# Splitting a two-layer model's second feed-forward between two batches, and giving each stream its own PSUM banks

### What is the reference?

```python
# x: (8, 512, 128); every _tlin is x @ w.T * s
def _L0_attn_ref(X, Wq, Wk, Wv, Wc, Ltri):
    KVc = cumsum(einsum('blhd,blhe->blhde', K, V), axis=1)      # 16 heads of 8
    Y = einsum('blhd,blhde->blhe', Q, KVc)
    ...
    return Y @ Wc.T
def _L0_ffn_ref(x, w_gate, w_up, w_down):                       # inner width 352
    h = silu(fp4_linear(x, w_gate)) * fp4_linear(x, w_up)       # both sides quantized in blocks of 16
    return fp4_linear(h, w_down)
def _L1_attn_ref(x, w_attn, w_proj): ...                        # rotary, window of 64, softmax, 16 heads
def _L1_ffn_ref(x, w1_w, w1_s, w2_w, w2_s, h1_w, h1_s, h2_w, h2_s, w3_w, w3_s):
    h = silu(_tlin(x, w1_w, w1_s)) * _tlin(x, w2_w, w2_s)       # 128 -> 512
    h = gelu(_tlin(h, h1_w, h1_s))                              # 512 -> 512
    h = gelu(_tlin(h, h2_w, h2_s))                              # 512 -> 512
    return _tlin(h, w3_w, w3_s)                                 # 512 -> 128
x = layernorm(x + L0_attn(x)); x = layernorm(x + L0_ffn(x))
x = layernorm(x + L1_attn(x)); x = layernorm(x + L1_ffn(x))
```

### Which lines change?

- Stream `c` ends after blocks 0 and 1 of the second hidden layer. Blocks 2 and 3 (`d_hidden`), the output matmuls (`d_out`) and the last norm form a fourth stream `d`, run in the next body for the batch before, in pieces between the attention steps. The first body (no `d`), the body of the last batch (no `a`) and a body of `d` alone are written out; six bodies are in the loop.
- Every hidden block is cut in two halves of six matmuls, and `a_scores`, `a_state`, `a_y`, `a_proj` and the quantization of the hidden activations are cut too, so that pieces of other streams stand between them.
- PSUM banks: two for `a`, two for `c` and `d`, four for `b` (with one of `a` and one of `c` lent to its sums). Where `a_gate` and `c_gate` had two pairs of banks each, they have one pair, and a step waits for the readers of the step before.
- `a_turn` and the first part of `a_proj` stand ahead of `b_turn` instead of behind it.
- The scale of the last layer is folded into its weights once. The turned keys `kx_w` are written half by DVE and half by ACT, from two banks, for which PE turns the keys twice. `act_warm` is a one-column activation of Silu, Exp or Gelu ahead of the first real one. `hid4_q` loses its padding, so the last block of `a_turnh` and `a_down` is 96 deep.

```diff
-        hid4_q = sb("hid4_q", [P, NT, I4P])
+        hid4_q = sb("hid4_q", [P, NT, I4])
...
         hn, hg = (hh_nat[:, 1, :, :].rearrange("p k n -> p (k n)")[:, k * 2 * I4:(k + 1) * 2 * I4] for k in range(2))
-        hid2_f = quarter(0).rearrange("p (k n) -> p k n", k=NK)
+        hid2_own = sb("hid2_own", [P, 2, L])
+        hid2_f = [hid2_own[:, k, :] for k in range(2)] + [
+            hid4_q[:, :, :].rearrange("p t n -> p (t n)")[:, k * L:(k + 1) * L] for k in range(2)]
+        act_warm = sb("act_warm", [P, 1])
...
         EARLY_TURNS = 2
-        HH_TURNED = 5 + 2 * NK
+        HH_TURNED = W3_TURN = 5 + 2 * NK
...
 
-        KV_BANK = (3, 0)
...
+        TURNA_BANK, KV_BANK, Q_BANK, K_BANK, SCORE_BANK, STATE_BANK, VA_BANK, Y_BANK, ZA_BANK = (
+            A0, (A1, A0), A1, A0, (A1, A0), (A1, A0), A1, A0, A0)
+        TURNQ_BANK, GATE_BANK, UP_BANK, TURNH_BANK, DOWN_BANK = A0, A0, A1, (A0, A1, A1, A0), A1
+        TURNW_BANK, QK_BANK, VW_BANK, TURNQK_BANK, TURNM_BANK, SUM_BANK = Q0, (Q1, Q2), Q3, (Q0, Q1, Q2), Q0, (A1, C1)
+        TURNF_BANK, FFN_BANK, HIDDEN_BANK, OUT_BANK = C1, (C0, C1), (C0, C1), C0
 
         def slots(g):
...
         ORDER = [
-            ("b_turn",), ("a_turn",), ("b_proj",), ("a_proj",), ("b_values",), ("b_turnqk",), ("a_scores",), ("b_max", 0),
-            ("a_state",), ("b_max", 1), ("a_values",), ("b_max", 2), ("b_max", 3), ("b_split",), ("a_y",), ("b_turnm",), ("a_norm",), ("a_normed",),
-            ("a_quant",), ("b_score", 0), ("b_score", 1), ("b_weigh", 0), ("b_score", 2), ("b_weigh", 1), ("b_out", 0),
-            ("a_turnq",), ("b_norm", 0), ("b_weigh", 2), ("b_normed", 0), ("b_out", 1), ("a_gate", 0), ("a_gate", 1), ("a_up", 0),
-            ("b_norm", 1), ("a_up", 1), ("a_gate", 2), ("a_gate", 3), ("b_normed", 1), ("a_up", 2), ("c_turn",), ("a_up", 3),
-            *[("c_gate", o) for o in range(NK)], ("c_hidden", 1, 0), ("a_quanth", 0), *[("c_hidden", 1, o) for o in range(1, NK)],
-            ("a_turnh", 0), ("a_quanth", 1), ("c_hidden", 2, 0), ("c_hidden", 2, 1), ("a_turnh", 1), ("c_hidden", 2, 2),
-            ("a_down",), ("a_norm2",), ("a_normed2",), ("c_hidden", 2, 3), ("c_out",), ("c_norm",), ("c_normed",),
+            ("a_turn",), ("a_proj", 0), ("d_hidden", 2, 2, 0), ("b_turn",), ("a_proj", 1), ("b_proj",), ("b_values",),
+            ("d_hidden", 2, 2, 1), ("b_turnqk",), ("a_scores", 0), ("a_scores", 1), ("b_max", 0), ("d_hidden", 2, 3, 0),
+            ("a_scores", 2), ("a_scores", 3), ("b_max", 1), ("d_hidden", 2, 3, 1), ("a_state", 0), ("b_max", 2), ("d_out", 0),
+            ("a_state", 1), ("b_max", 3), ("a_values",), ("d_out", 1), ("b_split",), ("d_norm",), ("a_y", 0), ("b_turnm",),
+            ("a_y", 1), ("b_score", 0), ("a_norm",), ("d_normed",), ("a_normed",), ("a_quant",), ("b_score", 1), ("b_weigh", 0),
+            ("b_score", 2), ("b_weigh", 1), ("b_out", 0), ("a_turnq",), ("b_norm", 0), ("b_weigh", 2), ("b_normed", 0), ("b_out", 1),
+            ("a_gate", 0), ("b_norm", 1), ("a_up", 0), ("a_gate", 1), ("a_up", 1), ("b_normed", 1), ("a_gate", 2), ("c_turn",),
+            ("a_up", 2), ("c_gate", 0), ("a_gate", 3), ("a_up", 3), ("c_gate", 1), ("a_quanth", 0, 0), ("c_gate", 2), ("c_gate", 3),
+            ("c_hidden", 1, 0, 0), ("c_hidden", 1, 0, 1), ("a_quanth", 0, 1), ("c_hidden", 1, 1, 0), ("c_hidden", 1, 1, 1),
+            ("c_hidden", 1, 2, 0), ("a_turnh", 0), ("a_quanth", 1, 0), ("c_hidden", 1, 2, 1), ("c_hidden", 1, 3, 0), ("c_hidden", 1, 3, 1),
+            ("a_quanth", 1, 1), ("c_hidden", 2, 0, 0), ("c_hidden", 2, 0, 1), ("a_turnh", 1), ("c_hidden", 2, 1, 0), ("a_down",),
+            ("c_hidden", 2, 1, 1), ("a_norm2",), ("a_normed2",),
         ]
 
         NORM_PARTS = (1, 1, 2, 1)
...
 
-        def both_halves(steps, i):
+        BATCH = {"a": 1, "b": 0, "c": 0, "d": -1}
+
+        def body(steps, i, streams="abcd"):
             for name, *which in ORDER:
-                if name in steps:
-                    steps[name](i + 1 if name[0] == "a" else i, *which)
+                if name in steps and name[0] in streams:
+                    steps[name](i + BATCH[name[0]], *which)
+
+        def all_bodies(eng, steps):
+            body(steps, 0, "abc")
+            with eng.Fori(1, B - 1) as i:
+                body(steps, i)
+            body(steps, B - 1, "bcd")
+            body(steps, B, "d")
 
         def first_half(steps, j, late):
...
+            def a_proj(j, part):
+                if part == 0:
+                    for n in range(2):
+                        act.wait_ge(p["kva"], 2 * j + n + 1)
+                        act.activation(kv_a[:, 2 * n:2 * n + 2, :],
+                                       bank[KV_BANK[n]][:, :].rearrange("p (t n) -> p t n", t=2), ACT.Copy).then_inc(a["kva"], 1)
+                    return
                 act.wait_ge(p["qTa"], j + 1)
                 for r in range(R):
-                    act.activation(qx_a[:, :, r, :], by_chunk(bank[1]), ACT.Copy,
+                    act.activation(qx_a[:, :, r, :], by_chunk(bank[Q_BANK]), ACT.Copy,
                                    scale=const("row_group")[:, r:r + 1]).then_inc(a["qxa"], 1)
                 act.wait_ge(p["kTa"], j + 1)
                 for m in range(M):
-                    act.activation(kx_a[:, :, m, :], by_chunk(bank[2]), ACT.Copy,
+                    act.activation(kx_a[:, :, m, :], by_chunk(bank[K_BANK]), ACT.Copy,
                                    scale=const("row_head")[:, m:m + 1]).then_inc(a["kxa"], 1)
 
...
 
             def a_turnq(j):
+                act.activation(act_warm[:, :], ident[:, 0:1], ACT.Silu)
                 act.wait_ge(p["xqT"], j + 1)
                 act.activation(xqT[:, :], bank[TURNQ_BANK][:, :], ACT.Copy).then_inc(a["xqT"], 1)
...
             def a_turnh(j, half):
                 for t in (2 * half, 2 * half + 1):
                     act.wait_ge(p["hqT"], NT * j + t + 1)
-                    act.activation(hid4_T[:, t, :, :], bank[TURNH_BANK[t]][:, 0:I4P].rearrange("p (k n) -> p k n", n=P),
-                                   ACT.Copy).then_inc(a["hqT"], 1)
+                    ps = bank[TURNH_BANK[t]][:, 0:I4P].rearrange("p (k n) -> p k n", n=P)
+                    act.activation(hid4_T[:, t, 0:2, :], ps[:, 0:2, :], ACT.Copy)
+                    act.activation(hid4_T[0:I4 - 2 * P, t, 2, :], ps[0:I4 - 2 * P, 2, :], ACT.Copy).then_inc(a["hqT"], 1)
 
...
 
             def b_turnqk(i):
-                act.wait_ge(p["qkT"], 2 * i + 1)
+                act.wait_ge(p["qkT"], 3 * i + 1)
                 act.activation(qT_w[:, :], bank[TURNQK_BANK[0]][:, :], ACT.Copy).then_inc(a["qTw"], 1)
+                act.wait_ge(p["qkT"], 3 * i + 3)
+                for m in range(M // 2, M):
+                    act.activation(kx_w[:, :, m, :], by_chunk(bank[TURNQK_BANK[2]]), ACT.Copy,
+                                   scale=const("row_head")[:, m:m + 1]).then_inc(a["kxw"], 1)
+
+            def b_split(i):
+                act.activation(act_warm[:, :], ident[:, 0:1], ACT.Exp)
 
             def b_turnm(i):
...
             def c_gate(i, o):
                 act.wait_ge(p["gf"], 2 * NK * i + 2 * o + 1)
-                act.activation(h_f[:, o, :], bank[FFN_BANK[2 * o % 4]][:, :], ACT.Silu,
+                act.activation(h_f[:, o, :], bank[FFN_BANK[0]][:, :], ACT.Silu,
                                scale=s_cols[:, 0, o:o + 1]).then_inc(a["silu_f"], 1)
...
                 act.wait_ge(v["h0"], NK * i + o + 1)
                 high(i, o, 0, o)
 
-            def c_hidden(i, n, o):
-                if n == 1 and o == 0:
-                    high0(i, NK - 1)
+            def c_hidden(i, n, o, part):
+                if part == 0:
+                    if n == 1 and o == 0:
+                        high0(i, NK - 1)
+                        act.activation(act_warm[:, :], ident[:, 0:1], ACT.Gelu)
+                    return
                 if n == 1:
                     act.wait_ge(v["lo"], NK * i + o + 1)
                 act.wait_ge(p[f"h{n}"], NK * i + o + 1)
-                dst = h_f[:, o, :] if n == 1 else hid2_f[:, o, :]
-                act.activation(dst, bank[HIDDEN_BANK[o]][:, :], ACT.Gelu,
+                dst = h_f[:, o, :] if n == 1 else hid2_f[o]
+                act.activation(dst, bank[HIDDEN_BANK[o % 2]][:, :], ACT.Gelu,
                                scale=s_cols[:, 1 + n, o:o + 1]).then_inc(a[f"gelu{n}"], 1)
                 if n == 1:
                     act.wait_ge(a["gelu1"], NK * i + o + 1)
                     high(i, NK + o, 1, o)
 
...
                     if g % 2 == 1:
                         dve.wait_ge(w_turned, g + 1)
-                        dve.tensor_copy(dst, turned(g)).then_inc(w_dve, 1)
+                        if g == W3_TURN:
+                            dve.wait_ge(d_ffn, 16 * LOADS["ffn"])
+                            dve.tensor_tensor(dst, turned(g), s3_row[:, :].unsqueeze(1).to_broadcast([P, NK, P]), ALU.mult).then_inc(w_dve, 1)
+                        else:
```

(217 more changed lines are left out.)

78 lines of the change are left out of this document (32 added, 46 removed).

### What did one profiled run look like?

The page is one execution under the profiler, slowest core; times in us unless marked ns, Lnnn a source line. Parts: engine busy times, 40 slices in busy tenths (PEclk is TensorE's granted clock), DMA queues, the critical chain, the costliest instruction groups (busy, mean ns, idle before and its releaser), DMA issues.

```text
span 924.6 us, 28466 instructions
## 1 busy us (share of the span) xinstructions
PE 711.9 (77%) x12787; PEld 558.5 (60%) x12787; DVE 539.8 (58%) x1057; ACT 331.4 (36%) x489; POOL 111.5 (12%) x139
## 2 busy tenths in 40 slices
PE   2555578998689978988689878987789877975685
PEld 1453456676467756676467656676567755762574
DVE  4255565766469455856477556846576647854331
ACT  1312143434235333534244424623344514520251
POOL 2000000121002100111002100210002101220021
PEclk9857697999899978999799979998799979995788
DMA  6000000000000000000000000000000000000000
GB/s 208 1 13 1 1 3 15 1 1 15 15 2 1 14 4 15 1 1 15 14 2 1 14 4 15 1 2 14 15 2 1 14 4 3 1 5 10 2 1 11
DMA packets 13496, 10.65 MB, mean 12 GB/s; under 512 B 753, under 2 KB 12097, under 8 KB 13377
## 3 DMA queue, kind: packets, MB, share of 16 engines
q1 hardware_dynamic: 13376, 8.74, 3.2%
HBM read 6.64 MB, written 2.10 MB: 9 GB/s over the span
## 4 chain that ended last, share of the span: by engine, by line
issue 41%; DVE 27%; PE 24%; POOL 4%; ACT 3%; SPq 1%; POOLq 0%; DMA 0%; DVEq 0%; ACTq 0%
PE quad L1089 3%; DVE shared L573 3%; PE quad L916 2%; DVE hid_q L576 2%; POOL ln_rs L387 2%; DVE hh_nat L574 2%; PE quad L1082 2%; PE quad L1078 2%; PE quad L1079 2%; DVE rope_c L723 2%; DVE q_amax L565 2%; DVE hh_nat L568 2%; DVE ln_st L613 1%; DVE hid_f L749 1%; DVE q_sc L566 1%
## 5 line engine op out<-in xcount | busy, mean ns | idle before, releaser
L710 DVE TENSOR_REDUCE max_w<-quad 128x16 f32<-128x1536 f32 x32 | 56.2, 1756 | 56.2 <-PE quad L970 56.0
L385 POOL TENSOR_TENSOR ln_ve<-ln_mv,eps 128x4 f32<-128x4 f32 (+1 forms) x40 | 7.9, 197 | 643.2 <-DVE ln_mv L618 643.2
L392 POOL TENSOR_TENSOR hid_f<-shared,hid_f 128x512 fp32r<-128x512 f32 x32 | 44.6, 1394 | 132.9 <-ACT hid_f L507 132.7
L1082 PE MATMUL bank<-hid_f,hh_T 128*128 128x512 f32 x128 | 50.9, 398 | 0.4 <-POOL hid_f L392 0.4
L1078 PE MATMUL quad<-hid_f,hh_T 128*128 128x512 f32 x128 | 51.1, 400 | 0.0
L1078 PE MATMUL bank<-hid_f,hh_T 128*128 128x512 f32 x128 | 50.7, 396 | 0.0
L1079 PE MATMUL bank<-hid_f,hh_T 128*128 128x512 f32 x128 | 50.0, 391 | 0.0
L1082 PE MATMUL quad<-hid_f,hh_T 128*128 128x512 f32 x128 | 49.9, 390 | 0.0
L1079 PE MATMUL quad<-hid_f,hh_T 128*128 128x512 f32 x128 | 49.8, 389 | 0.0
L993 PE MATMUL quad<-qT_w,shared_w 32*128 32x96 f32 (+2 forms) x1024 | 36.9, 289 | 16.1 <-ACT hh_nat L498 14.9
L458 ACT ACTIVATE shared<-bank 32x512 f32<-32x512 f32 x32 | 18.8, 588 | 84.8 <-PE bank L819 84.2
(11 more groups left out here) (220 smaller groups left out, 1789.6 us busy)
## 6 DMA issues: line engine op xcount, KB each, us to landing
x_in<-in_L_attn_X_dram SPq DMA_DIRECT2D x8, 256.0 KB, 2.8
hh_nat<-in_L_ffn_h_w_dram SPq DMA_DIRECT2D x2, 1024.0 KB
out_dram<-x_out SPq DMA_DIRECT2D x8, 256.0 KB, 2.4
shared_w<-in_L_ffn_w_w_dram SPq DMA_DIRECT2D x2, 256.0 KB
cst<-in_consts_dram SPq DMA_DIRECT2D x1, 436.0 KB, 3.6
x<-in_L_ffn_w_w_dram SPq DMA_DIRECT2D x1, 256.0 KB
yT_w<-in_L_attn_w_attn_dram SPq DMA_DIRECT2D x1, 192.0 KB, 2.6
shared_w<-in_L_ffn_w_down_dram SPq DMA_DIRECT2D x1, 176.0 KB, 2.5
```

Of the source, the lines that this page charges most:

```text
L392: nc.gpsimd.tensor_tensor(hid_f[1][:, 1, o, :], h_f[:, o, :], hid_f[1][:, 0, o, :], ALU.subtract).then_inc(g_lo, 1)
L710: dve.tensor_reduce(max_w[:, t, :, :], by_head(quad).rearrange("p r m k n -> p r m (k n)"), AX.X, ALU.max, negate=True).then_inc(v["max"], 1)
L1082: last = pe.matmul(ps, w[:, 0, k, :], x[:, 1, k, :], start=False, stop=(k == NK - 1))
```

### What were the times without the change?

| | us |
|---|---|
| median of 3 runs (lowest to highest) | 929.98 (927.47 to 939.68) |
| the profiled execution, its own time | 926.77 |
| its span in the profile | 924.6 |
| PE busy (share of the span) | 711.9 (77%) |
| DVE busy | 539.8 (58%) |
| ACT busy | 331.4 (36%) |
| POOL busy | 111.5 (12%) |

### What happened to the run time?

New time over old: 1.056, so slower.

The changed kernel takes 979.65 us (976.31 to 981.55) against 929.02 us, the median of four runs of the kernel before: 1.056 times the time before, with a 95% interval of 1.0511 to 1.0608. It is slower by some 50 us, and the forecast was 894 us.

A forecast was written before the change was run, and what follows sets the result against it. No engine was taken as full; PE led, busy 84.9 of 102.5 us a body. Gaps and clock less the debits gave about 6.5 us in seven bodies, 45 us, less 9 us back: 930 less 36 is 894 us (864 to 926).

The forecast's parts named there:

- the term for the banks: Gate stages: the single pair of banks, together with the third turn, costs about 1 us a body.
- PE's gaps in the attention stages can be filled: Attention stages: PE's idle pieces can be filled or spread by long matmuls between the bursts, 5 us a body.
- gaps and clock: Attention stages: 5 us a body for PE's gaps, 2 to 3 us more for the low clock with dense matmuls between.
- the later norm: First norm of stream a: coming later, it delays a's quantization; counted only in the slower case of about 955 us.
- way to the other side: Late norm and single banks in series make PE wait for DVE at each body's end: 3 us a body, about 955 us.
- the end of the body gains little: End of the body: DVE is busy 9.26 of 9.70 us with the quantization, which stays whole, so little is gained.
- The ends: First layer of batch 0, second of batch 7 without partner, fewer banks, more seams of 2.0 us: about 9 us back.
- the chance of 0.07 given to slower: Whole kernel: chance of slower 0.07, against 0.69 for faster by over 2% and 0.24 for within 2%.

### Why was the prediction wrong?

The prediction was 894 us (864 to 926), faster; the kernel took 979.65 us against 929.02 us.

- **The main cause is the single pair of PSUM banks for the two gate stages.** Giving only the gates their second pair back, from banks that the windowed attention leaves idle at that time, took the changed kernel from 979.65 us, 1.056 of before, to 924.91 us, 1.0029 of the kernel before timed beside it. Putting only the single pair into the kernel before, with nothing else of the change, took that one from 925.40 to 983.72 us (1.0646). In one body of each, the gate stages take 14.5 us before, 23.5 us after, 15.0 us with the second pair back, and 23.5 us in the old kernel with one pair. There, 7.5 of the 9.0 us are in the gates of `a`, 1.4 in those of `c`.
- **The step that failed is the term for the banks.** The prediction named the single pairs on its debit side and sized them, together with the third turn of the keys, at about 1 us a body. Added to the kernel before, the single pairs cost 7.5 us a body (102.0 to 109.5 us between down projections). The term missed that a gate block is a chain: matmuls of PE (1.5 us), Silu on ACT (0.46 us), product on DVE (0.5 us). With one pair the next matmuls wait for all of it, and for whatever DVE does first: 1.11 us for the bare chain, 1.73 us where the norm of the windowed attention (a reciprocal of 1.76 us in it) stood ahead of the product, and in a batch's gates of `c` 3.2 us where DVE was given six quantization operations in between. It also put nothing down for the clock: the stage went from 1.00 to 0.86 granted, and behind the wait of 3.22 us a 512-column matmul shows 0.63 us instead of 0.39.
- **That PE's gaps in the attention stages can be filled was right.** From the down projection to the first scores of `b` the body went from 49.85 to 45.40 us, and the granted clock there from 0.83 to 1.00. The sum had 7 to 8 us a body for gaps and clock, and about that came: the 4.5 us, with 4.1 us of long matmuls added to the stretch and some 1.7 us of others moved out of it, are an estimated 7 us. PE's idle time in it fell from 10.5 to 6.5 us.
- **What was gained there didn't reach the gates.** In the changed kernel PE reaches the scores 4.5 us sooner and the first gate of `a` 1.7 us later than before. The stretch between them took 15.0 us before and 21.2 us after. PE waits 2.35 us for the quantization of `a`, and behind that its clock is halved in part (0.86 over the stretch). That quantization hangs on the first norm of `a`, whose matmuls came only 1.1 us sooner and whose four scaling operations took 2.62 instead of 1.12 us beside GpSimd, so that it ended 59.8 us behind the down projection, against 59.9 before: PE came earlier to a chain that ended at the same time. The sum had nothing for this stretch; the prediction named the later norm only in its way to the other side. With the banks repaired, moving that norm ahead of the scores and GpSimd's work away from it brought 924.91 down to 916.18 us, 0.9903 of before (0.9858 to 0.9947). That 1%, instead of the 4% of the forecast, is all that the rest of the change gained in these runs.
- **With the single pairs the same repair brought nothing** (986.69 us). PE reached the gates 1.6 us sooner, and the gate stages then took 28.2 us at a clock of 0.72 instead of 23.5 us at 0.86.
- **Moving the early part of the quantization back brought nothing either** (976.69 us with one pair, 930.21 us with two). It removes the wait of 3.2 us and adds a wait for the finished quantization. The prediction's reading that the end of the body gains little because DVE's quantization holds it was right as to the gain: the end took 19.2 us instead of 23.1, and 4.1 us of matmuls had left it. As to the cause it holds with the quantization at its old place (38.5 us of waits for it, 12.8 in the changed kernel); in the changed kernel PE is idle for only 0.4 us of the end, at a clock of 0.88 instead of 1.00.
- **The ends:** 9 us were put down for them. The head grew by 8.0 us and the tail shrank by 6.2 us, so they were 2 us of the 50 by which the span grew.
- **The way to the other side** had the single banks and the late norm in it, at 3 us a body and about 955 us (seven bodies of 3 us on 930 are 951, with the ends 960). The mechanism was the right one, except that it put PE's waits for DVE at the end of the body, where they were in the gates and ahead of them; its size, 6.9 us a body, was more than twice that, and the chance of 0.07 given to slower was too small for a term that had been sized by no row.
- How much is waiting and how much clock can be read from the old kernel with one pair. In six of its seven bodies the gate stages took 23.2 to 23.5 us at 0.78; in one they took 20.0 us at 1.00, with the same 6.1 us of idle time. Against 14.5 us that is about 5.5 us for the waits and 3.5 us for the clock.
- What stays open: why the clock stayed up in that one body, what the norm's place and GpSimd's work are worth apart, and whether a body with the last part of the feed-forward at its old place would do as well as 916 us with the other repairs. None of the three was tried.

The Trainium skill, in "SBUF — State Buffer", section "SBUF: two separate sides", describes DVE and GpSimd as sharing one pair of SBUF ports that one of them holds for a whole instruction, where the DVE operation runs in a mode with two ports or reads two inputs from SBUF. The trace agrees in its times, though it doesn't tell the mode: four DVE operations took 1.5 us more beside two GpSimd operations of 1.04 us each, and the first and the second of them took 0.98 and 1.20 us instead of 0.35 and 0.34, each ending 0.1 us behind the end of one of the two.

The Trainium skill, in "TensorE: Matmul & The Clock Gate", section "A second HAM failure mode: psum-queue depth-cycling", tells of a kernel in which short idle times of PE between groups of matmuls made its clock go back and forth. The traces agree: with one pair, and waits of 1.1 to 3.2 us, the gate stages ran at a granted clock of 0.86, 0.78 and 0.72 in three kernels, and with two pairs at 0.99 and 1.00. They also show that it need not: one body with one pair and the same waits ran at 1.00.

### What carries over to other kernels?

Before giving a stage fewer PSUM banks, write out the chain that frees one bank (matmul, activation, product, with their durations) and compare it with the matmuls that can run meanwhile; add what DVE or ACT has in its queue ahead of them. Where nothing filled it, the second pair was worth 8.5 us to 9 us a body in the gate stages here, more than the gaps it was taken to fill. Banks can be lent by stage as well as owned by stream: here four banks of the windowed attention were idle just when the gates needed them. When work is moved into the gaps of a stage, look for the chain on another engine that ends the stage, since PE coming 4.5 us earlier to it gave only a longer wait and a lower clock here.
